# First-layer expert matrices of a mixture of experts loaded on 128 partitions in place of 127

**Profile.** The page is one execution under the profiler, slowest core; times in us unless marked ns, Lnnn a source line. Parts: engine busy times, 40 slices in busy tenths (PEclk is TensorE's granted clock), DMA queues, the critical chain, the costliest instruction groups (busy, mean ns, idle before and its releaser), DMA issues. The chain is left out here.

```text
span 1980.5 us, 30824 instructions
## 1 busy us (share of the span) xinstructions
PE 1669.0 (84%) x10277; PEld 1111.9 (56%) x10277; DVE 1171.3 (59%) x3054; ACT 772.9 (39%) x1957; POOL 752.7 (38%) x976
## 2 busy tenths in 40 slices
PE   6500465998999999999999997869999999999999
PEld 5400353776576555765557655445765565655656
DVE  6600367678675756757567575466757645564654
ACT  2200212443564555645556454315645622222222
POOL 3100536344475645747457475003656400000000
PEclk7855656999999999999999998979999999999999
DMA  5002101221000000000000000000000264734452
GB/s 192 25 25 80 35 2 36 77 70 39 10 7 1 1 1 6 7 1 1 1 6 7 1 1 1 0 1 1 1 1 1 68 198 118 208 117 136 133 162 86
DMA packets 63708, 92.48 MB, mean 47 GB/s; under 512 B 10952, under 2 KB 29000, under 8 KB 62784
## 3 DMA queue, kind: packets, MB, share of 16 engines
q1 hardware_dynamic: 61504, 86.31, 14.0%
q0 software_dynamic: 2048, 4.20, 0.7%
HBM read 80.51 MB, written 9.96 MB: 46 GB/s over the span
## 5 line engine op out<-in xcount | busy, mean ns | idle before, releaser
L1620 POOL TENSOR_TENSOR rows<-rows,rinv 128x512 f32<-128x512 f32 x192 | 198.7, 1064 | 117.4 <-DVE rinv L1860 117.4
L2531 ACT ACTIVATE region_b<-psum 128x512 f32<-128x512 f32 x132 | 78.8, 597 | 257.7 <-PE psum L2493 257.7
L1784 ACT ACTIVATE rows<-psum,nmax 128x512 f32<-128x512 f32 x192 | 130.0, 683 | 123.4 <-DVE nmax L1853 123.3
L2505 PEld LDWEIGHTS psum<-region_c,region_b 128*128 128x128 f32 x1024 | 132.1, 192 | 56.5 <-issue 43.8
L2569 DVE TENSOR_TENSOR region_b<-region_b,psum 128x512 f32<-128x512 f32 x128 | 87.8, 686 | 127.9 <-ACT region_b L2531 125.7
L1852 DVE TENSOR_REDUCE lg<-psum 128x2 f32<-128x1024 f32 x128 | 155.6, 1216 | 3.2
L1969 POOL TENSOR_TENSOR rows<-rows,rinv 128x128 f32<-128x128 f32 (+2 forms) x192 | 127.4, 686 | 76.4 <-DVE rinv L2138 76.4
L2133 DVE TENSOR_REDUCE nmax<-psum 128x1 f32<-128x128 f32 (+3 forms) x256 | 113.5, 485 | 41.6 <-PE psum L2015 40.5
L1864 DVE COPY turned<-psum 128x512 f32<-128x512 f32 x128 | 88.2, 689 | 80.4 <-PE psum L1680 79.5
L1668 PE MATMUL psum<-region_a,region_b 64*128 64x256 f32 x1024 | 130.6, 391 | 6.0 <-ACT rows L1784 2.9
L2505 PE MATMUL psum<-region_c,region_b 128*128 128x128 f32 x1024 | 133.5, 275 | 1.9 <-DVE region_b L2577 1.9
(11 more groups left out here) (747 smaller groups left out, 3600.9 us busy)
## 6 DMA issues: line engine op xcount, KB each, us to landing
pt<-gates SPq DMA_DIRECT2D x128, 128.0 KB, 3.0
ysb<-gates SPq DMA_DIRECT2D x128, 128.0 KB, 3.7
region_a<-in_eg SPq DMA_DIRECT2D x32, 256.0 KB, 3.4
region_a<-in_eu SPq DMA_DIRECT2D x32, 256.0 KB, 3.5
region_c<-in_weights SPq DMA_DIRECT2D x32, 256.0 KB, 4.6
sorted<-kctx SPq DMA_DIRECT2D x2, 1536.0 KB, 12.8
region_b<-sorted SPq DMA_DIRECT2D x12, 256.0 KB, 3.2
made<-rows SPq DMA_DIRECT2D x12, 256.0 KB, 2.4
```

Of the source, the lines that this page charges most:

```text
L1620: nc.gpsimd.tensor_tensor(row(u, j), row(u, j), rinv[:, 2 * u + j:2 * u + j + 1].broadcast_to([P, S]), ALU.mult).then_inc(s.pn, 1)
L1784: nc.scalar.activation(row(u, j), s_bank(u, j), ACT.Exp, bias=nmax[:, 2 * u + j:2 * u + j + 1], accum_out=sum_column(u // T, u % T, j)).th ...
L2505: mm = nc.tensor.matmul(bank(7)[:, P * t:P * (t + 1)], htb[:, i % 2, P * t:P * (t + 1)], wd, start=(i == 0 and t == 0), stop=(i == n_items ...
```

**Old kernel.**

| | before |
|---|---|
| median of 3 runs | 1987.57 us (1983.64 to 1988.05) |
| the profiled execution | 1982.25 us, its span 1980.5 us |
| TensorE (PE) busy | 1669.0 us (84%) |
| VectorE (DVE) busy | 1171.3 us (59%) |
| ScalarE (ACT) busy | 772.9 us (39%) |
| GpSimd (POOL) busy | 752.7 us (38%) |
| mean granted clock of TensorE | 0.92 |

**Computes.**

```python
E, K, D, F, EPS = 8, 2, 128, 512, 1e-05
def _layernorm(h, g, b):
    mu = h.mean(axis=-1, keepdims=True)
    var = ((h - mu) ** 2).mean(axis=-1, keepdims=True)
    return (h - mu) * jax.lax.rsqrt(var + EPS) * g[:, None, :] + b[:, None, :]
...
xt = x.reshape(-1, D)                                        # W1 is (E, D, F), b1 is (E, F)
...
h = jnp.einsum('td,edf->etf', xt, W1) + b1[:, None, :]
h = _layernorm(jax.nn.relu(h), g1, be1)
y = jnp.einsum('etf,efd->etd', h, W2) + b2[:, None, :]
...
x = x + jnp.tanh(g_ffn[1]) * _L1_ffn_ref(_layernorm(x, axis=-1), ...)
```

**Patch.** The matrices and the broadcasts of their last rows are loaded on all 128 partitions, and the subtraction covers 128 partitions, so that the last row becomes zero by itself. The bias rows, which were the last of these loads, are loaded onto the last partition in the second block, where the sync engine waits for them ahead of its loads of pages.

```diff
--- before.py
+++ after.py
@@ -426,11 +426,9 @@
 
         def load_first_matrices(sp, s):
 
-            lo = early_at["b1"][0]
             for e in range(E8):
-                sp.dma_start(w1[0:D - 1, e, 0:F1], a["w1"][0:D - 1, e, :]).then_inc(s.w1_in, 16)
-                sp.dma_start(last_row(e)[0:D - 1, :], a["w1"][D - 1:D, e, :].broadcast_to([D - 1, F1])).then_inc(s.w1_in, 16)
-            sp.dma_start(w1[D - 1:D, :, 0:F1], a["early"][0:E8, lo:lo + F1].rearrange("(o e) f -> o e f", o=1)).then_inc(s.w1_in, 16)
+                sp.dma_start(w1[:, e, 0:F1], a["w1"][:, e, :]).then_inc(s.w1_in, 16)
+                sp.dma_start(last_row(e), a["w1"][D - 1:D, e, :].broadcast_to([D, F1])).then_inc(s.w1_in, 16)
 
         def clear_sorted(sp, s):
 
@@ -594,9 +592,8 @@
                 for e in range(E8):
                     yield 20 + e
                     if e == 0:
-                        pool.wait_ge(s.w1_in, 16 * (2 * E8 + 1))
-                    rows = w1[0:D - 1, e, 0:F1]
-                    nc.gpsimd.tensor_tensor(rows, rows, last_row(e)[0:D - 1, :], ALU.subtract)
+                        pool.wait_ge(s.w1_in, 16 * 2 * E8)
+                    nc.gpsimd.tensor_tensor(w1[:, e, 0:F1], w1[:, e, 0:F1], last_row(e), ALU.subtract)
 
             return record(tensor=tensor, vector=vector, scalar=scalar, gpsimd=gpsimd)
 
@@ -2629,9 +2626,12 @@
             def sync(sp):
                 sp.wait_ge(sf.inputs, 5 * 16)
                 sp.wait_ge(sg.inputs, 5 * 16)
+                lo = early_at["b1"][0]
+                sp.dma_start(w1[D - 1:D, :, 0:F1],
+                             a["early"][0:E8, lo:lo + F1].rearrange("(o e) f -> o e f", o=1)).then_inc(sw.table_in, 16)
                 lo = at["be2"][0]
                 sp.dma_start(be2_rows[:, :, :], over(a["weights"][0:E8, lo:lo + D], 0, [P, E8, D])).then_inc(sw.table_in, 16)
-                sp.wait_ge(sw.table_in, 16)
+                sp.wait_ge(sw.table_in, 32)
                 sp.wait_ge(scattered_1[0], 16 * K1 * GT)
                 for q in range(3):
                     load_pages(sp, s_pages, q)
```

**Predicted.** The prediction took GpSimd's 127.84 us wait for a load, with the other compute engines stopped behind it, to bound the kernel where the change acts. It summed 1987.6 - 124 = 1863.5 us, range 1856 to 1873.

**Effect.** The kernel now needs 6.1% less time.

The kernel takes 1865.68 us (median of 4 runs, 1865.39 to 1867.37) against 1986.92 us before (median of 4, 1983.64 to 1988.05). The medians differ by 121.2 us. Over all runs the ratio is 0.9394, 95% interval 0.9378 to 0.9410, which is 117 to 124 us less (the two medians alone give 0.9390).

A forecast was written before the change was run, and what follows sets the result against it.

The forecast's parts named there:

- The main cause: 127 rows in one transfer: Loads in the first block: one of 16 DMA engines carries a 127-row transfer; GpSimd waits 127.84 us, until 198.68 us.
- The rival that the prediction named: Queue or 2 KB rows set the rate: seventeen transfers stay at 10.5 us each, time 1987 us; within 0.2%: 0.03.
- Broadcasts are not slow in themselves: Loads: a broadcast of 512 KB to 128 partitions lands in 4.8 us, so broadcasting is not what is slow.
- The 10.57 us of one issue: Load queue in the first block: held for 10.57 us by one transfer of 127 rows.
- the whole wait goes: GpSimd's first subtraction on the matrices: loads land at 45 to 55 us, before it arrives at 70.84 us.
- The 128th partition: GpSimd's subtractions on the matrices: one more partition costs them nothing.
- what follows GpSimd's start: Softmax after four subtractions: GpSimd needs VectorE's maximum at 78.4 us, gaining 125 us; VectorE gains at least 119.2 us.
- GpSimd as the busiest engine behind the wait: After VectorE resumes behind its last maximum, GpSimd is the busiest, so the gain should stay near 124 us.
- The bias row in the next block: Second block: the bias row sits beside a broadcast whose users come much later, adding nothing on the path.

**Why the prediction was right, and where it was a little off.**

- **The main cause: 127 rows in one transfer.** The prediction held that a transfer of 127 rows is carried by one of the 16 DMA engines, and that sixteen such transfers in a row, with the bias row behind them, kept GpSimd waiting for 127.84 us. The runs show it. With the transfers cut into 112 and 15 rows and everything else as before, the kernel took 1865.38 us, as with the change (1865.68 us). A load of 127 rows of 2 KB took 12.93 us from issue to landing, one of 128 rows 2.68 us and one of 126 rows 2.80 us. While the transfers of 127 rows ran, the mean busy share of the DMA engines was 0.07, about one of 16. By the page DMA: Bandwidth & Descriptors of the Trainium skill (section on why a DMA increments its semaphore by 16), a transfer goes to as many engines as the largest number up to 16 that divides the slowest dimension of both its sides. The measured times agree, with 4.21 us for 125 rows, which would go to 5 engines, and 5.12 us for 124, which would go to 4. The rival that the prediction named, that the queue or the 2 KB rows set the rate, falls: 126 and 128 rows of 2 KB went through the same queue in about a fifth of the time.
- **Broadcasts are not slow in themselves.** The prediction read that from a broadcast on 128 partitions. With the matrices on 128 rows and only the broadcasts on 127, the kernel took 1908.89 us in one run and GpSimd waited for 50.62 us; with both on 128 rows it did not wait. So each kind of transfer had its part, by its count of rows.
- **The 10.57 us of one issue.** The prediction took them for the time of the transfer that is issued. The run with only the broadcasts on 127 rows shows that the long issue stands behind a slow transfer: the fast matrices' issues took 10.56 us and the slow broadcasts' own 0.68 us. As all sixteen transfers had 127 rows, nothing in the sum hung on it.
- **The wait was on the path that sets the end.** The prediction said that the whole wait goes, as the loads land at 45 to 55 us, before GpSimd needs them. They landed near 42 us (an estimate from the last issue at 32.03 us and 9.9 us to landing), and the stores behind them were done at 49.5 us. GpSimd now starts at 70.13 us where it started at 198.68 us. The first block, the kernel's stage up to its first barrier, ends 121.8 us earlier, and the medians differ by 121.2 us. The 128th partition cost the subtractions nothing, as predicted: four took 4.93 us in place of 4.92 us.
- **The term that was mis-sized: what follows GpSimd's start.** The prediction counted a gain of 124 us, with the first of VectorE's softmax maxima, for which GpSimd waits next, done at 78.4 us. It was done at 80.1 us (79.45 + 0.69), though GpSimd started 0.7 us earlier than in that count. VectorE's resumption behind its last maximum, put at 119.2 us or more of gain, moved by 117.6 us (205.30 to 87.72). Four layer-norm operations of VectorE, which had run while GpSimd waited, now meet the subtractions: 1.30 us for one in place of 0.34 us, 4.95 us in place of 1.11 us for the four. With the subtractions held until they and the sum behind them are done, they took 1.11 us and, in one profile, the first block ended 123.7 us earlier than before (232.66 - 108.97), near the predicted 124. The times alone, with 117 to 124 us in their interval, cannot tell 121.8 from 124; the traces do. By the page SBUF — State Buffer of the Trainium skill (section "Who interferes with whom"), VectorE's `tensor_scalar` can take a pair of ports that it shares with GpSimd, and the second to issue blocks until the first is done. The four durations, each about that of one subtraction (1.27 us), agree; GpSimd shows no wait the other way, with its 4.93 us. The runs show that VectorE's four slow down where they meet the subtractions, and not that these ports are the reason.
- **GpSimd as the busiest engine behind the wait.** That held. From its first softmax step to its last GpSimd took 22.35 us (80.22 to 102.57) and stood still for about 1.1 us of them, in short waits for VectorE's maxima. Before, the same twenty operations ran without a gap in 21.01 us (203.56 to 224.57), as VectorE had made the first maxima during the long wait.
- **The bias row in the next block.** The prediction gave it no cost. The first load of pages, ahead of which the bias row now goes, moved by the same 121.8 us as the end of the first block, so it has none.

**What to carry to other kernels.**

Look at the number of rows of a transfer before its bytes: 127 rows cost 12.93 us where 126 cost 2.80 us and 128 cost 2.68 us, and cutting the 127 into 112 and 15 did as well as loading 128. The sign here was a DMA rate of about one sixteenth of what the other loads reach (25 against about 380 GB/s), over slices in which loads were waited for. When a long wait is taken away, ask which operations used to run inside it: here four of VectorE's met GpSimd's and gave back about 2 us.

**What the runs showed that I had not expected.**

- VectorE's 128x128 operation from SBUF to SBUF with scalars slowed from 0.34 to 1.30 us beside GpSimd's subtraction. Its additions that read one operand from PSUM did not slow: four took 2.47 us beside the subtractions and 2.46 us without.
- In the timeline of the sync engine the issue that stands for 10.5 us is one behind a slow transfer. With 127 rows in the broadcasts alone, the issues of the matrices took 10.56 us and those of the broadcasts 0.68 us.
